# Attention row maxima: transpose on VectorE, two PSUM banks each for differences and bases, six pairs ahead of the steps

### What does this kernel compute?

```python
x = x + 0.5 * _L0_ffn_ref(_layernorm(x), w_gate, w_up, w_down)
q, k, v = (einsum(_layernorm(x), W) + b)          # 16 heads of 64
att = jax.nn.softmax(einsum('bhqd,bhkd->bhqk', q, k) / 8, axis=-1)
x = x + einsum(att @ v, Wo) + bo
x = x + 0.5 * _L0_ffn_ref(_layernorm(x), w_gate, w_up, w_down)
```

### Which lines change?

- The maxima are reduced to f16, in a 128 x 32 buffer with 16 columns used, and VectorE transposes its 32 x 32 blocks. The turning matmul on TensorE and the copy out of PSUM (which also added the constant shift) go. The constant becomes the bias of the exponential.
- The turned row lies in four pieces of 16 x 32, so it is stored by 8 DMAs a head, not 2.
- Up to the end of the pairs ahead of the steps, differences alternate between PSUM banks 4 and 6, bases between 5 and 7. In the steps they have one bank each, as before.
- In a tile of the V stage all six projection matmuls come first, then both pairs; before, they were interleaved.
- `OFF` goes from 10 to 6: six pairs run ahead of the steps, all before the first scores. In the steps there is no slot without a pair followed by a doubled one; a head's maxima are reduced at step 26 of its 32, before at 23.
- The V rows of a head are loaded in two halves. For head 0 the first half is loaded during the V stage.

```diff
-OFF = 10
-SHIFT = 8.0 * math.log(256.0)
+SQ = 32
+OFF = 6
+SHIFT = math.log(256.0)
...
-        mrow = sb("mrow", [T, 2, P], F16)
-        mneg = sb("mneg", [P, 2, T], F32)
+        mneg = sb("mneg", [P, 2, SQ], F16)
+        mrow = sb("mrow", [P, 2, SQ], F16)
...
-        TURN = (MXH - OFF + 1, 2 * MXH - OFF + 1)
+        FULL = (MXH - OFF, 2 * MXH - OFF)
+        def diff_bank(g):
+            return 4 if g < AHEAD and g % 2 else 6
+        def base_bank(g):
+            return 5 if g < AHEAD - 1 and g % 2 else 7
...
             def store_mrow(a):
                 for row in (0, DK):
-                    sp.dma_start(mb[row:row + 1, a, :].rearrange("o (t p) -> o t p", t=T), mrow[:, a, :]
-                                 ).then_inc(mrow_in[a], 16)
+                    dst = mb[row:row + 1, a, :].rearrange("o (t s p) -> o t s p", t=T, p=SQ)
+                    for s in range(P // SQ):
+                        sp.dma_start(dst[:, :, s, :], mrow[s * SQ:s * SQ + T, a, :]).then_inc(mrow_in[a], 16)
...
-            def put_row(h):
-                dve.wait_ge(max_turned, h + 1)
-                nc.vector.tensor_scalar(mrow[:, h % 2, :], ps[0:T, 7, 0:P], SHIFT, None, ALU.add
-                                        ).then_inc(mrow_done, 1)
+            def turn_row(h):
+                dve.wait_ge(mneg_ready, h + 1)
+                if h >= 2:
+                    dve.wait_ge(mrow_in[h % 2], M_STORES * (h // 2))
+                nc.vector.transpose(mrow[:, h % 2, :], mneg[:, h % 2, :]).then_inc(mrow_done, 1)
...
             def diff(g):
-                if g:
+                if g > AHEAD:
                     pe.wait_ge(relu_done, g)
-                nc.tensor.matmul(ps[:, 6, :], mq[0:DK, h % 2, n // 2 * P:(n // 2 + 1) * P],
+                elif g >= 2:
+                    pe.wait_ge(relu_done, g - 1)
+                nc.tensor.matmul(ps[:, diff_bank(g), :], mq[0:DK, h % 2, n // 2 * P:(n // 2 + 1) * P],
...
             def base(g):
-                if g:
+                if g >= AHEAD - 1:
                     pe.wait_ge(max_done, g)
-                if n == 0 and h:
-                    pe.wait_ge(mrow_done, h)
+                elif g >= 2:
+                    pe.wait_ge(max_done, g - 1)
...
-                        if c == 1 and n == 2:
-                            last.then_inc(vproj_done, 1)
-                    diff(2 * t + c)
-                    if t or c:
-                        base(2 * t + c - 1)
-            base(MXH - 1)
+                last.then_inc(vproj_done, 1)
+                for g in (2 * t, 2 * t + 1):
+                    diff(g)
+                    base(g)
...
-            turn_max(0)
-            diff(MXH)
-            for g in range(MXH + 1, AHEAD):
-                if g == MXH + OFF // 2:
-                    for s in range(LEAD):
-                        score(s, 0)
+            for g in range(MXH, AHEAD):
                 diff(g)
-                base(g - 1)
+                if g < AHEAD - 1:
+                    base(g)
+            for s in range(LEAD):
+                score(s, 0)
```

More of the change, by code:

```diff
@@ L55 @@
 QK_STORES = (32, 48)
-M_LOADS, SET_LOADS = 80, 128
+M_LOADS, SET_LOADS, M_STORES = 80, 128, 128
 def macaron_kernel(nc, y, wq_t, wk_t, wv_t, wo_t, bq, bk, bv, bo, w_gate, w_up, w_down, out):
@@ L90, in macaron_kernel @@
         wd_t = sb("wd_t", [P, FC, D], F32)
-        warm = sb("warm", [P, 4], F32)
+        warm = sb("warm", [P, 8], F32)
         stats = sb("stats", [P, T, 6], F32)
@@ L99, in macaron_kernel @@
         qinv = sb("qinv", [P, T * D // QB], F32)
-        mrow = sb("mrow", [T, 2, P], F16)
-        mneg = sb("mneg", [P, 2, T], F32)
+        mneg = sb("mneg", [P, 2, SQ], F16)
+        mrow = sb("mrow", [P, 2, SQ], F16)
+        shift = sb("shift", [P, 1], F32)
         mx = sb("mx", [P, 2, MXH], F32)
@@ L158, in macaron_kernel @@
         rl = [C(QW) for _ in range(2)]
-        junk = C(QW)
+        junk = [C(QW) for _ in range(2)]
         ot_ = C(2 * OB * QW, F16)
@@ L235, in macaron_kernel @@
             sem("diff_done"), sem("relu_done"), sem("base_done"), sem("max_done"))
-        mneg_ready, max_turned, mrow_done = sem("mneg_ready"), sem("max_turned"), sem("mrow_done")
+        mneg_clear, mneg_ready, mrow_done = sem("mneg_clear"), sem("mneg_ready"), sem("mrow_done")
         ocopy, inv_done = sem("ocopy"), sem("inv_done")
@@ L307, in load_set, with load_v_half @@
                 sp.dma_start(qb[DK:P, a, :], q_hi[r, :]).then_inc(set_in[a], 16)
+            def load_v_half(n, a, half):
+                t = slice(half * T // 2, (half + 1) * T // 2)
+                sp.dma_start(vs[:, a, t, :], v_all[:, t, bass.ds(n, 1), :].rearrange("p t o c -> p t (o c)")
+                             ).then_inc(v_in[a], 16)
             def load_v(n, a):
-                sp.dma_start(vs[:, a, :, :], v_all[:, :, bass.ds(n, 1), :].rearrange("p t o c -> p t (o c)")
-                             ).then_inc(v_in[a], 16)
+                for half in range(2):
+                    load_v_half(n, a, half)
             def store_mrow(a):
                 for row in (0, DK):
-                    sp.dma_start(mb[row:row + 1, a, :].rearrange("o (t p) -> o t p", t=T), mrow[:, a, :]
-                                 ).then_inc(mrow_in[a], 16)
+                    dst = mb[row:row + 1, a, :].rearrange("o (t s p) -> o t s p", t=T, p=SQ)
+                    for s in range(P // SQ):
+                        sp.dma_start(dst[:, :, s, :], mrow[s * SQ:s * SQ + T, a, :]).then_inc(mrow_in[a], 16)
             store_qk(0, 0, slice(0, P))
@@ L341, in _ @@
                     store_v(i + 1, s)
+                if i == 1:
+                    for s in range(4):
+                        sp.wait_ge(v_out[s], DMA_CREDIT + 16 * 2)
+                    load_v_half(0, 0, 0)
             sp.wait_ge(mrow_done, 1)
@@ L345, in _ @@
                 sp.wait_ge(v_out[s], DMA_CREDIT + 16 * T // 4)
-            load_v(0, 0)
+            load_v_half(0, 0, 1)
             load_set(DK, 1)
@@ L469, in _ @@
             nc.gpsimd.memset(one, 1.0).then_inc(pads, 1)
+            nc.gpsimd.memset(shift[:, :], SHIFT).then_inc(pads, 1)
             pool.wait_ge(bias_added, 1)
@@ L664, in relu @@
                     act.wait_ge(max_done, g - 1)
-                nc.scalar.activation(rl[g % 2], ps[:, 6, :], ACT.Relu).then_inc(relu_done, 1)
+                nc.scalar.activation(rl[g % 2], ps[:, diff_bank(g), :], ACT.Relu).then_inc(relu_done, 1)
             for t in range(T):
@@ L679, in exp @@
                 act.wait_ge(scores, g + 1)
+                if g == 0:
+                    act.wait_ge(pads, 3)
                 if s >= LEAD:
@@ L682, in exp @@
                 nc.scalar.activation(pf[:, s % RING, :].rearrange("p (b c) -> p b c", b=2),
-                                     ps[:, 2 * (s % 2):2 * (s % 2) + 2, :], ACT.Exp, scale=DK ** -0.5
+                                     ps[:, 2 * (s % 2):2 * (s % 2) + 2, :], ACT.Exp, scale=DK ** -0.5, bias=shift[:, 0:1]
                                      ).then_inc(exps, 1)
@@ L693, in copy_o @@
                                      ACT.Copy).then_inc(ocopy, 1)
-            relu(MXH)
-            for g in range(MXH + 1, MXH + OFF // 2):
+            load_table(2, ACT.Exp)
+            for g in range(MXH, AHEAD):
                 relu(g)
@@ L699, in _ @@
                 exp(s, 0)
-            for g in range(MXH + OFF // 2, AHEAD):
-                relu(g)
             for p in range(PAIRS):
@@ L706, in _ @@
                     ahead = not (last and j + LEAD >= PS)
-                    if j - 1 in TURN and g <= HEADS_MAX:
-                        relu(g - 1)
                     if g < HEADS_MAX:
@@ L712, in _ @@
                         exp(j + LEAD, p)
-                    if j + 1 not in TURN and g + 1 < HEADS_MAX:
+                    if g + 1 < HEADS_MAX:
                         relu(g + 1)
@@ L718, in _ @@
                         copy_o((j + 1) // STEPS, p)
-            load_table(2, ACT.Sqrt)
+            load_table(3, ACT.Sqrt)
             for n in range(UNITS * PAIRS):
@@ L734, in _ @@
             square_root(6, T - 4, T)
-            load_table(3, ACT.Silu)
+            load_table(4, ACT.Silu)
             silu(PAIRS)
@@ L956, in pair_max @@
                 dve.wait_ge(relu_done, g + 1)
+                if g >= 2:
+                    dve.wait_ge(max_done, g - 1)
                 par, n = g // MXH % 2, g % MXH
-                nc.vector.tensor_tensor_reduce(out=junk, in0=ps[:, 7, :], in1=rl[g % 2], scale=1.0, scalar=LOW,
+                nc.vector.tensor_tensor_reduce(out=junk[g % 2], in0=ps[:, base_bank(g), :], in1=rl[g % 2], scale=1.0, scalar=LOW,
                                                op0=ALU.add, op1=ALU.max, accum_out=mx[:, par, n:n + 1]
@@ L964, in row_of_max @@
                 dve.wait_ge(max_done, MXH * (h + 1))
-                nc.vector.tensor_reduce(mneg[:, h % 2, :], mx[:, h % 2, :].rearrange("p (q k) -> p q k", k=2),
```

(54 more changed lines are left out.)

### What does the profiler show before the change?

How to read it: one execution, slowest core, us unless ns; L and a number is a source line. 1 busy time by engine, 2 the same in 40 slices (tenths; PEclk the granted TensorE clock), 3 DMA queues, 4 the chain that set the end, 5 groups by cost and what they waited for, 6 DMA issues and landing times.

```text
span 1258.6 us, 35213 instructions
## 1 busy us (share of the span) xinstructions
PE 1131.2 (90%) x13979; PEld 698.3 (55%) x13979; DVE 1119.8 (89%) x2062; ACT 982.0 (78%) x1308; POOL 757.6 (60%) x885
## 2 busy tenths in 40 slices
PE   1578677699999999999999999999999999998776
PEld 0354222266666666666666666666666666667654
DVE  6887987599999999999999999999999999884786
ACT  2446776598898989898898989888898989667743
POOL 4740021057766777677767776777667776993541
PEclk9899989799999999999999999999999999999987
DMA  4002966705051414415050522315051412000000
GB/s 120 1 1 85 324 259 219 193 2 111 3 111 27 86 26 87 96 18 111 3 111 2 111 63 50 78 35 111 2 111 27 86 43 45 3 2 2 2 13 22
DMA packets 65636, 88.10 MB, mean 70 GB/s; under 512 B 39040, under 2 KB 48192, under 8 KB 65472
## 3 DMA queue, kind: packets, MB, share of 16 engines
q1 hardware_dynamic: 65472, 85.84, 27.8%
HBM read 58.36 MB, written 27.33 MB: 68 GB/s over the span
## 4 chain that ended last, share of the span: by engine, by line
PE 75%; DVE 9%; ACT 6%; POOL 4%; issue 4%; DMA 2%; SPq 0%; ACTq 0%; POOLq 0%; DVEq 0%
PE ps L1266 26%; PE ps L1287 20%; PE ps L1211 11%; PE ps L1291 9%; PE ps L1135 2%; POOL arena L484 1%; ACT arena L665 1%; PE ps L1239 1%; PE ps L1110 1%; DMA dk_lo<-arena 1%; DVE arena L800 1%; DVE arena L992 1%; DVE arena L834 1%; PE ps L1363 1%; ACT arena L572 1%
## 5 line engine op out<-in xcount | busy, mean ns | idle before, releaser
L977 DVE TENSOR_TENSOR arena<-arena 128x768 f16<-128x768 f32 (+1 forms) x512 | 570.8, 1117 | 12.5 <-ACT arena L682 12.5
L682 ACT ACTIVATE arena<-ps 128x1024 f32<-128x1024 f32 x512 | 522.5, 1027 | 43.6 <-PE ps L1266 36.7
L484 POOL TENSOR_TENSOR arena<-arena 128x256 f16<-128x256 f32 (+1 forms) x512 | 345.1, 676 | 294.1 <-ACT arena L682 294.1
L1287 PEld LDWEIGHTS ps<-arena 128*128 128x128 bf16 x4096 | 358.5, 97 | 113.8 <-issue 73.1
L1266 PE MATMUL ps<-arena 64*128 64x512 f16 x3328 | 408.4, 378 | 0.0
L1287 PE MATMUL ps<-arena 128*128 128x129 f16 x4096 | 399.3, 222 | 3.8 <-POOL arena L484 3.3
L958 DVE CUSTOM_DVE_ANT_0 arena<-ps,arena 128x512 f32<-128x512 f32 x512 | 351.8, 687 | 54.3 <-PE ps L1221 49.8
L1291 PE MATMUL ps<-arena 128*128 128x65 f16 x4096 | 388.8, 193 | 0.0
L665 ACT ACTIVATE arena<-ps 128x512 f32<-128x512 f32 x512 | 305.1, 596 | 79.5 <-PE ps L1211 74.9
L1291 PEld LDWEIGHTS ps<-arena 128*128 128x128 f16 x4096 | 362.7, 98 | 0.0
L1266 PEld LDWEIGHTS ps<-arena 64*128 64x128 f16 x3328 | 164.6, 95 | 163.2 <-issue 2.8
(11 more groups left out here) (131 smaller groups left out, 1002.4 us busy)
## 6 DMA issues: line engine op xcount, KB each, us to landing
arena<-q_hi SPq DMA_DIRECT2D x64, 256.0 KB, 5.1
v_all<-arena SPq DMA_DIRECT2D x16, 516.0 KB, 2.7
arena<-v_all SPq DMA_DIRECT2D x16, 516.0 KB, 9.7
arena<-dk_hi SPq DMA_DIRECT2D x32, 256.0 KB, 4.1
arena<-q_lo SPq DMA_DIRECT2D x32, 256.0 KB, 6.1
arena<-dk_lo SPq DMA_DIRECT2D x32, 256.0 KB, 6.8
q_hi<-arena SPq DMA_DIRECT2D x8, 512.0 KB, 2.6
q_lo<-arena SPq DMA_DIRECT2D x8, 512.0 KB, 2.6
```

The source lines that it names most:

```text
L484: nc.gpsimd.tensor_tensor(pl[:, r, 0:n], pf[:, r, 0:n], pf[:, r, 0:n].bitcast(BF16)[:, 1::2], ALU.subtract).then_inc(split_p, 1)
L682: nc.scalar.activation(pf[:, s % RING, :].rearrange("p (b c) -> p b c", b=2), ps[:, 2 * (s % 2):2 * (s % 2) + 2, :], ACT.Exp, scale=DK ** -0.5
L977: nc.vector.tensor_tensor(pl[:, r, n:2 * QW], pf[:, r, n:2 * QW], pf[:, r, n:2 * QW].bitcast(BF16)[:, 1::2], ALU.subtract).then_inc(split_ ...
L1287: nc.tensor.matmul(o, pf[:, r, cols].bitcast(BF16)[:, 1::2], vt, start=(k == 0 and i == 0 and q % 2 == 0), stop=False, skip_group_check=True)
```

### What were the times without the change?

| | value |
|---|---|
| time, median of 3 | 1260.61 us (1256.11 to 1260.93) |
| the profiled execution: time, span | 1260.4 us, 1258.6 us |
| busy: PE, DVE, ACT, POOL | 90%, 89%, 78%, 60% |
| PE busy, DVE busy in 400 to 1000 us (steps) | 99.7%, 96% |
| V projection, first to last matmul start | 170.9 to 224.4 us |
| granted TensorE clock, 230 to 245 us | 0.61 |
| relu of a difference (ACT L665) | 0.60 us, x512 |
| pair maximum (DVE L958) | 0.69 us, x512 |
| V copy (ACT L673), V low part (DVE L992) | 1.03 us, 1.22 us |
| turning matmuls of the maxima (PE L1227), first, last | 229.1, 1077.7 us, 282 ns each, x32 (two a head) |
| row store (DMA, 4 KB each, two a head) | 0.60 us each on the issuing queue, 1.7 us from issue to landing |

### Faster or slower?

New time over old: 1.0065, so slower.

The changed kernel is slower: 1264.87 us (median of 12, 1262.5 to 1271.31) against 1257.30 us before (median of 12, 1254.43 to 1260.93). The ratio is 1.0065, 95% interval 1.0046 to 1.0084. The prediction was 1247 us, range 1230 to 1264.

The account below looks back on a forecast made before the run. In the steps it took TensorE as 99.7% and VectorE as 96% busy; in the V stage VectorE's 2.5 us a tile was the limit. The terms -8 -7 +2 -13 +12 gave -14 us, 1247 us, range 1230 to 1264.

Parts of the forecast that it names:

- V stage: Tile loop before the first row: two banks and projection first give 2.6 us a tile instead of 3.11, 8 us less.
- Between the first row and the first weighing: Stretch of 19 us before the steps: six pairs run under the row's 6 us of stores, 7 us less.
- Four pairs moved from ahead of the steps into their end: Last steps, where TensorE is busy: the four pairs no longer ahead are made up there, 2 us more.
- The turn of the maxima into a row: In the steps: a turn costs some 1.3 us, 0.9 expected back, 13 us less over 15 heads.
- The late row: Head changes: row ready three steps later, TensorE waits about 1.2 us at most changes, 0.8 counts, 12 us more.
- The strongest way to slower: TensorE stops 2.5 us at 15 head changes (37 us), turn gives nothing back: 1285 us; over 0.5% slower 0.12.

### Why was the prediction wrong?

**The main cause.** With six pairs ahead of the steps, TensorE comes to a head's first scores 5.2 us after that head's row of maxima is made, but the last of the eight stores that carry the row lands only 6.1 to 7.6 us after it. TensorE, which was busy 99.7% of the time in the steps, stands still at all 15 head changes, 24.0 us in all, and each time the scores start 0.09 us after that landing. With eight pairs ahead and nothing else altered the kernel takes 1228.5 us instead of 1264.9, and its heads 55.2 us instead of 57.8. So taking six pairs and not eight costs 36 us, more than the 31 us that the rest of the change saves (1228.5 us against 1259.2 for the kernel before, measured together).

**V stage, forecast 8 us less: right in kind, 1.5 us too large.** I expected two banks each and the projection first to make the loop span two tiles, 2.6 us a tile instead of 3.11. Nine of the 15 distances from tile to tile come to that, 2.35 and 2.80 us in turn, the others to 3.0 to 6.6; from the first projection matmul to the first row 6.5 us were saved. No run tests the banks and the order apart.

**Between the first row and the first weighing, forecast 7 us less: right.** 19.1 us became 11.9.

**Four pairs moved from ahead of the steps into their end, forecast 2 us more: somewhat large.** The last 31 steps take 0.9 us longer.

**The turn of the maxima into a row, forecast 13 us less: right in kind, too small.** In the kernel before, the two steps with the turn take 4.72 us instead of 3.34. All of that 1.38 us went, not the 0.9 that I forecast, while two other steps take 0.22 us more. Without a late row (eight pairs ahead) the first 15 heads are 16.6 us shorter together: 55.2 us against 56.4 for each of 14, and 54.0 against 53.9 for the 15th. The Trainium skill, page "VectorE: DVE Perf Modes", section "The three transpose paths", says that VectorE's transpose works on blocks of 32 x 32 only. The trace agrees: the one instruction left the row in four pieces on four groups of partitions, and that is why eight stores replaced two.

**The late row, forecast 12 us more: this is the term that failed; it measured 36 us.** That is by the medians, six pairs ahead against eight; in the profiled execution, the slowest of its kernel, it is 40 us. I wrote that eight stores need 6 us, that under 5 us are there, and that TensorE waits 1.2 us, "of which 0.8 counts". The wait was foreseen, its cost was not. The 40 us are made up as follows.

- The wait, 24 us. It is 0.95 us at the least, less than my 1.2, but 1.6 in the mean. I took the median landing, 1.7 us after the issue. It ranges from 1.6 to 3.2, the eight issues took 5.0 to 5.9 us, and the scores wait for the last of the eight. At eight of the 15 changes they started over 6.5 us after the row.
- What counts of it. I let a third be made up. Nothing is: where the clock did not fall, each us more of waiting made the head a us longer. With a wait of 0.95 us it lost 1.63 us against the kernel with eight pairs ahead, with one of 2.27 us 2.94.
- The steps just before the wait, 9 us. The loss is 0.67 us more than the wait, in every head whose clock did not fall. Some 0.5 us of it lies in the last steps before the scores, where TensorE waits for VectorE's split of the exponentials, which took 1.53 us there and 0.95 us with eight pairs ahead; that VectorE is the cause of all of it is not shown. The kernel with the row in two stores, where no score waits for a store, also loses 0.75 us a head. I had nothing for this in the sum.
- The clock, 7 us. At four changes the granted clock fell right after the gap; in one such window of 4 us it was 0.58, and 16 score matmuls took 3.58 us instead of 1.90. Heads with about the same lateness show the price: scores 7.48 us after the row and no fall, 58.2 us; 7.58 us and a fall, 59.9 us.

With the measured terms the sum is -6.5 -7.1 +0.9 -16.6 +40.3 = +11 us, and the two profiled executions differ by 10.6. With the 36.4 us of the medians in place of 40.3 it is +7, and the medians differ by 7.6. The strongest way to slower that I named was a wait of 2.5 us at each change, 37 us, together with a turn that gives nothing back. The first half came in its size, though the wait itself was 1.6 us; the second did not. The sum reckoned with the median landing alone and had no term for the clock.

The Trainium skill, page "DMA: Bandwidth & Descriptors", section "Issuing engines are not separate DMA queues", calls the issuing time "usually small relative to the DMA itself". Here the measurement says otherwise, and it decides: one issue takes 0.59 of the 1.7 us from issue to landing, and eight in a row take 5.0 us on the queue.

**What else it could have been.** The exponential gained a bias operand and went from 1.025 to 1.116 us, 512 times. Without the operand the kernel still took 1261.0 us. With it, the pace of the undisturbed steps is the same as before the change, to 0.01 us. So it cost a few us at most. The Trainium skill, page "ScalarE: Activation LUTs", section "What ACT_TABLE_LOAD costs", gives about 93 ns for each such operand; the trace agrees with 91. A gradual price per pair ahead is also excluded: eight pairs ahead and ten take 1228.5 and 1230.4 us, six 1264.9.

Not settled: why VectorE's split takes up to 1.53 us behind the turn, where it took 0.95 us with eight pairs ahead; why single landings and issues are late (up to 3.2 and 1.5 us), and why the stretches ahead of the V stage and behind the steps, which were not altered, moved by 4.5 and -4.9 us in the profiled executions.

### What carries over to other kernels?

Before moving a hand-over later, write down when its consumer asks and when the last transfer lands, counting serial issues and the slowest landing, not the median; the cost of a margin is a step and not a slope, here nothing where the scores came 7.8 us after the row and 36 us where TensorE asked for it after 5.2. On an engine that is busy without a break, take every us of such a wait in full, allow for a clock fall after the longer gaps, and look whether another engine is already late at that point. And read "issue" idle ahead of an instruction that needs a transfer as a possible DMA wait: compare its start with the landing.

### What did the hardware show that I had not expected?

- A VectorE transpose of 128 x 32 f16 and one of 32 x 32 f16 both take 0.20 us. Four small ones in a row took 0.89 us.
- Pieces of 16 rows of 64 bytes cost as much as 16 rows of 256 bytes: about 0.6 us to issue and a median of 1.7 us to land. Cutting a transfer in four made it four times as long on the queue.
- In the steps, gaps of 1.87, 2.38, 2.51 and 3.20 us on TensorE were followed by a granted clock of 1.2 GHz in the work after them; after one of 2.27 us and ten of 0.95 to 1.8 us it stayed at 2.4 GHz.
- One VectorE instruction of one shape (the split, 128 x 768) took from 0.95 to 1.53 us in the steps of the changed kernel.
